# Edge tables of softplus weights, joined by predicated copies, in place of edge codes that are decoded

### What is the reference?

```python
w = jax.nn.softplus(edge_type_weights)
mask = jnp.full((N, N), -jnp.inf)
mask = mask.at[src, dst].set(w[edge_type - 1])
diag = jnp.diagonal(mask)
mask = mask.at[idx, idx].set(jnp.where(jnp.isneginf(diag), w[3], diag))
...
q = x @ wq.T + bq                       # k, v alike
q2 = (q @ wiq.T + biq)                  # k2, v2 alike, then split into 16 heads
scores = jnp.einsum('hnd,hmd->hnm', q2, k2) * scale + mask[None]
attn = jax.nn.softmax(scores, axis=-1)
```

### What was edited?

The tables now hold the weights themselves, with -1e30 for "no edge" in the first and 0 in the other two. The softplus is therefore made earlier: ScalarE does its steps in V tiles 1 to 3, VectorE finishes them in tile 5 and makes the diagonal block in tile 7, and GpSimd turns kinds into weights between its low parts of chunks 8 and 9. The first table is filled whole with "no edge"; its three diagonal blocks follow in SyncE's order behind chunk 16. Coming back, the first table lands in the mask itself, and the other two are copied over it where they are not zero.

```diff
@@ sync
-            for b in range(1, LISTS):
-                sp.dma_start(codes[b].rearrange("(m p n) -> p m n", m=NT, p=P), blank.to_broadcast([P, NT, N])
+            for b in range(LISTS):
+                fill = blank if b else no_edge
+                sp.dma_start(codes[b].rearrange("(m p n) -> p m n", m=NT, p=P), fill.to_broadcast([P, NT, N])
                              ).then_inc(codes_blank[b], 16)
-            sp.wait_ge(diag_ready, 1)
-            for m in range(NT):
-                rows_m = codes[0].rearrange("(m p n) -> p m n", m=NT, p=P)[:, m, :]
...
+            def fill_diagonal():
+                sp.wait_ge(diag_ready, 1)
+                sp.wait_ge(codes_blank[0], 16)
+                for m in range(NT):
+                    sp.dma_start(codes[0].rearrange("(m p n) -> p m n", m=NT, p=P)[:, m, m * P:(m + 1) * P], diag[:, :]
+                                 ).then_inc(codes_blank[0], 16)
...
             next_chunk(16)
+            fill_diagonal()
             load_ffn(7, 5)
@@ gpsimd
+            def edge_values():
+                parts = (VAL, NEG, SPARE, SPARE + 1)
+                pool.wait_ge(kind_ready, 1)
+                for w, to in enumerate(parts):
+                    chain.link(pool.tensor_scalar(ecol[:, to, :], ecol[:, TYP, :], float(w), ew[:, 5, w:w + 1],
+                                                  ALU.is_equal, ALU.mult))
...
-            for c in range(CIV + 2):
+            for c in range(CIV + 1):
                 low(c, c % RING)
+            edge_values()
+            low(CIV + 1, (CIV + 1) % RING)
...
                     else:
-                        pool.wait_ge(codes_blank[b], 16 * (1 if b else 3 * NT - 2))
+                        pool.wait_ge(codes_blank[b], 16 * (1 if b else 1 + NT))
...
-            for b, area in enumerate((SM[0], SM[1], mask)):
+            for b, area in enumerate((mask, SM[0], SM[1])):
@@ scalar, V stage (the same four activations leave the end of the inner V stage)
+                if s == 1:
+                    chain.step(act.activation(ew[:, 1, :], ew[:, 0, :], ACT.Abs))
+                    chain.step(act.activation(ew[:, 2, :], ew[:, 1, :], ACT.Exp, scale=-1.0))
+                elif s == 2:
+                    act.activation(ew[:, 3, :], ew[:, 2, :], ACT.Ln, bias=1.0).then_inc(soft_in, 1)
+                elif s == 3:
+                    act.activation(clip[:, 1, :], clip[:, 0, :], ACT.Exp, scale=-1.0).then_inc(soft_in, 1)
@@ vector
+                if s == 5:
+                    kind_weights()
+                if s == 7:
+                    diagonal()
...
             dve.wait_ge(code_back, 16 * LISTS)
-            chain.step(dve.tensor_tensor(mask, mask, SM[0], ALU.add))
+            later_edges(1)
             k_tile(5)
-            chain.step(dve.tensor_tensor(mask, mask, SM[1], ALU.add))
+            later_edges(2)
             k_tile(6)
-            kind = SM[0].bitcast(I32)
-            chain.step(dve.tensor_scalar(kind, mask.bitcast(I32), 21, 3, ALU.logical_shift_right, ALU.bitwise_and))
-            chain.step(dve.tensor_scalar(mask, mask, 0.0, NO_EDGE, ALU.is_equal, ALU.mult))
-            weight_of(0)
             k_tile(7)
-            weight_of(1)
-            weight_of(2)
...
             q_low(0)
-            weight_of(3)
             k_low(0)
```

More of the change, by code:

```diff
@@ L51 @@
 NO_EDGE = -1e30
+LEAST_WEIGHT = 1e-30
 QMAX = 127.0
@@ L107, in gnn_ffn @@
         diag = sb("diag", [P, P], F32)
+        apart = sb("apart", [P, P], F32)
         ew = sb("ew", [P, 8, 4], F32)
@@ L154, in gnn_ffn @@
         blank = scratch[:, 3 * C:3 * C + N].rearrange("p (a n) -> p a n", a=1)
+        no_edge = scratch[:, 2 * C + I_F:2 * C + I_F + N].rearrange("p (a n) -> p a n", a=1)
+        table_flat = [scratch[:, 2 * NT * N:3 * NT * N], scratch[:, 0:NT * N], scratch[:, NT * N:2 * NT * N]]
         gu_ps = PS[:, 2, :].bitcast(F16).rearrange("p (k i) -> p k i", k=KT)
@@ L212, in gnn_ffn @@
         diag_ready = sem("diag_ready")
+        kind_ready = sem("kind_ready")
         codes_blank = [sem(f"codes_blank{b}") for b in range(LISTS)]
@@ L385, in _ @@
                                base=0, pattern=[[-1, P]], channel_multiplier=1).then_inc(consts, 1)
-            pool.memset(scratch[:, 3 * C:3 * C + N], 0.0).then_inc(blank_ready, 1)
+            pool.memset(no_edge, NO_EDGE)
+            pool.memset(blank, 0.0).then_inc(blank_ready, 1)
             chain = Chain(pool, pool_chain)
@@ L391, in _ @@
                                base=-EC, pattern=[[-1, EC]], channel_multiplier=1).then_inc(rows_ready, 1)
-            SRC, DST, KEY, TYP, NEG, VAL = range(6)
+            SRC, DST, KEY, TYP, NEG, VAL, SPARE = range(7)
             pool.wait_ge(edges_in, 2 * 16)
@@ L403, in _ @@
             chain.step(pool.tensor_tensor(ecol[:, TYP, :], ecol[:, TYP, :], ecol[:, NEG, :], ALU.add))
[L404 to L409, removed]
+            pool.sem_inc(cols_ready, 1)
+            def edge_values():
[4 more added lines that the diff above has]
+                                                  ALU.is_equal, ALU.mult))
+                chain.join()
+                chain.link(pool.tensor_tensor(ecol[:, VAL, :], ecol[:, VAL, :], ecol[:, NEG, :], ALU.add))
+                chain.step(pool.tensor_tensor(ecol[:, SPARE, :], ecol[:, SPARE, :], ecol[:, SPARE + 1, :], ALU.add))
+                chain.step(pool.tensor_tensor(ecol[:, VAL, :], ecol[:, VAL, :], ecol[:, SPARE, :], ALU.add))
             def low(c, slot):
@@ L558, in _ @@
                 high((s + AHEAD) // STAGE, s + AHEAD, (s + AHEAD) % RING)
-                if s == 7:
+                if s == 1:
[5 more added lines that the diff above has]
+                    act.activation(clip[:, 1, :], clip[:, 0, :], ACT.Exp, scale=-1.0).then_inc(soft_in, 1)
+                elif s == 7:
                     ffn_take(0)
@@ L578, in _ @@
                                        ).then_inc(acc_free, 1)
[L581 to L584, removed]
             early(QT, CQ, BIAS_Q)
@@ L1140, in norm @@
                                   ALU.subtract, ALU.mult).then_inc(y_ready, 1)
-            dve.wait_ge(consts, 6)
-            dve.tensor_scalar(diag[:, :], ident[:, :], 1.75, None, ALU.mult).then_inc(diag_ready, 1)
             dve.wait_ge(x_in[0], 16)
@@ L1235, in low, with kind_weights, diagonal @@
                                   ALU.subtract).then_inc(w_low, 1)
+            def kind_weights():
+                dve.wait_ge(soft_in, 1)
+                chain.step(dve.scalar_tensor_tensor(ew[:, 4, :], ew[:, 0, :], 0.0, ew[:, 3, :], ALU.max, ALU.add))
+                dve.tensor_scalar(ew[:, 5, :], ew[:, 4, :], 1.0 / SCALE, LEAST_WEIGHT, ALU.mult, ALU.max
+                                  ).then_inc(kind_ready, 1)
+            def diagonal():
+                dve.wait_ge(kind_ready, 1)
+                chain.link(dve.tensor_scalar(diag[:, :], ident[:, :], 0.0, NO_EDGE, ALU.is_equal, ALU.mult))
+                chain.step(dve.tensor_scalar(apart[:, :], ident[:, :], ew[:, 5, 3:4], None, ALU.mult))
+                dve.tensor_tensor(diag[:, :], diag[:, :], apart[:, :], ALU.add).then_inc(diag_ready, 1)
             for s in range(8):
@@ L1266, in _ @@
             dve.wait_ge(soft_in, 2)
-            chain.step(dve.scalar_tensor_tensor(ew[:, 4, :], ew[:, 0, :], 0.0, ew[:, 3, :], ALU.max, ALU.add))
-            chain.step(dve.tensor_scalar(ew[:, 5, :], ew[:, 4, :], 1.0 / SCALE, None, ALU.mult))
             chain.step(dve.tensor_scalar(clip[:, 2, :], clip[:, 1, :], 1.0, None, ALU.add))
@@ L1281, in _, with later_edges @@
                 k_tile(s)
+            def later_edges(b):
+                chain.step(dve.copy_predicated(table_flat[0], table_flat[b].bitcast(I32), table_flat[b]))
             dve.wait_ge(code_back, 16 * LISTS)
-            chain.step(dve.tensor_tensor(mask, mask, SM[0], ALU.add))
+            later_edges(1)
             k_tile(5)
-            chain.step(dve.tensor_tensor(mask, mask, SM[1], ALU.add))
+            later_edges(2)
             k_tile(6)
-            kind = SM[0].bitcast(I32)
-            chain.step(dve.tensor_scalar(kind, mask.bitcast(I32), 21, 3, ALU.logical_shift_right, ALU.bitwise_and))
-            chain.step(dve.tensor_scalar(mask, mask, 0.0, NO_EDGE, ALU.is_equal, ALU.mult))
-            def weight_of(w):
-                chain.step(dve.tensor_scalar(SM[1], kind, kinds[:, w:w + 1], ew[:, 5, w:w + 1], ALU.is_equal, ALU.mult))
-                chain.step(dve.tensor_tensor(mask, mask, SM[1], ALU.add))
-            weight_of(0)
             k_tile(7)
-            weight_of(1)
-            weight_of(2)
             def q_low(t):
```

### Where does the old version spend its time?

How to read it: one execution, slowest core, us unless ns; L and a number is a source line. 1 busy time by engine, 2 the same in 40 slices (tenths; PEclk the granted TensorE clock), 3 DMA queues, 4 the chain that set the end, 5 groups by cost and what they waited for, 6 DMA issues and landing times.

```text
span 335.6 us, 6006 instructions
## 1 busy us (share of the span) xinstructions
PE 323.4 (96%) x2086; PEld 297.1 (89%) x2086; DVE 236.5 (70%) x613; ACT 183.3 (55%) x335; POOL 187.4 (56%) x250
## 2 busy tenths in 40 slices
PE   5999999999999999999799999999999999999984
PEld 5899998878999999999799999999999878887854
DVE  4857887954075554449985978879797875597864
ACT  4824258372843333333265968678595865243573
POOL 6886667456787667479946393563726757000000
PEclk9999999999999999999999999999999999999999
DMA  7997346567044434653232141303213120000005
GB/s 255 376 396 275 125 127 178 201 227 239 17 127 149 128 109 154 235 191 113 76 125 65 63 126 63 127 10 118 66 60 127 63 65 0 0 2 0 2 0 187
DMA packets 17371, 41.70 MB, mean 124 GB/s; under 512 B 3537, under 2 KB 8001, under 8 KB 17345
## 3 DMA queue, kind: packets, MB, share of 16 engines
q1 hardware_dynamic: 14432, 38.87, 34.0%
q0 software_dynamic: 2064, 1.80, 1.8%
q10 hardware_dynamic: 848, 0.70, 0.6%
HBM read 37.99 MB, written 3.37 MB: 123 GB/s over the span
## 4 chain that ended last, share of the span: by engine, by line
PE 84%; DVE 9%; ACT 2%; issue 1%; DMA 1%; POOL 1%; DVEq 0%; ACTq 0%
PE PS L744 60%; PE PS L901 5%; PE PS L889 5%; PE PS L877 4%; DVE scratch L1294 2%; PE PS L1036 2%; DVE scratch L1293 1%; PE PS L725 1%; DMA X<-in_x 1%; PE PS L1090 1%; PE PS L813 1%; PE PS L803 1%; PE PS L788 1%; PE PS L735 1%; PE PS L807 1%
## 5 line engine op out<-in xcount | busy, mean ns | idle before, releaser
L414 POOL TENSOR_TENSOR ring<-stage,ring 128x256 fp32r<-128x256 f32 x124 | 95.5, 804 | 40.6 <-ACT ring L497 39.4
L744 PE MATMUL PS<-XT,ring 128*128 128x384 f32 x528 | 93.6, 336 | 0.5 <-DVE QT L1196 0.5
L744 PEld LDWEIGHTS PS<-XT,ring 128*128 128x128 f32 x528 | 91.4, 188 | 0.9 <-issue 0.8
L431 POOL DMA_INDIRECT codes<-ecol,place x51 | 57.0, 1118 | 27.8 <-DMA codes<-ecol,place 15.2
L497 ACT ACTIVATE ring<-stage 128x1024 fp32r<-128x1024 f32 x52 | 54.3, 1057 | 7.1 <-issue 3.7
L602 ACT ACTIVATE scratch<-scratch,smx 128x384 f32<-128x384 f32 x48 | 28.9, 604 | 21.0 <-DVE smx L1316 21.0
L1234 DVE TENSOR_TENSOR ring<-stage,ring 128x1024 fp32r<-128x1024 f32 x21 | 25.6, 1225 | 16.6 <-ACT ring L497 16.6
L744 PE MATMUL PS<-QT,ring 128*128 128x384 f32 x192 | 35.6, 339 | 1.5 <-DVE Q L1303 1.5
L744 PE MATMUL PS<-AT,ring 128*128 128x384 f32 x192 | 35.2, 338 | 0.0
L744 PEld LDWEIGHTS PS<-QT,ring 128*128 128x128 f32 x192 | 33.1, 188 | 2.1 <-issue 2.1
L744 PEld LDWEIGHTS PS<-AT,ring 128*128 128x128 f32 x192 | 33.0, 188 | 1.5 <-issue 1.5
(11 more groups left out here) (201 smaller groups left out, 477.8 us busy)
## 6 DMA issues: line engine op xcount, KB each, us to landing
stage<-in_weights SPq DMA_DIRECT2D x56, 512.0 KB
V<-in_w_gate_up SPq DMA_DIRECT2D x4, 512.0 KB
scratch<-codes POOLq DMA_DIRECT2D x3, 576.0 KB, 6.9
X<-in_x SPq DMA_DIRECT2D x3, 512.0 KB, 5.0
out<-X SPq DMA_DIRECT2D x4, 384.0 KB, 2.6
codes<-scratch SPq DMA_DIRECT2D x2, 576.0 KB, 13.3
scratch<-in_w_gate_up SPq DMA_DIRECT2D x2, 512.0 KB
V<-in_w_down SPq DMA_DIRECT2D x5, 176.0 KB
```

Source lines behind the costliest of these rows:

```text
L414: ins = pool.tensor_tensor(ring[1][:, slot, piece], stage[:, slot % STAGE, piece], ring[0][:, slot, piece].bitcast(F32), ALU.subtract)
L431: pool.indirect_dma_start(codes[b].rearrange("(n a) -> n a", a=1), bass.IndirectOffsetOnAxis(ap=place[:, t:t + 1], axis=0), ecol[:, VAL, t ...
L744: ins = pe.matmul(outs, lhs[a], rhs[b], start=start and n == 0, stop=stop and n == 2, skip_group_check=True)
```

### What were the times without the change?

| what | value |
|---|---|
| device time, median of three runs | 338.96 us |
| span of the profiled execution | 335.6 us |
| TensorE matmul busy | 323.4 us (96%) |
| VectorE busy | 236.5 us (70%) |
| ScalarE busy | 183.3 us (55%) |
| GpSimd busy | 187.4 us (56%) |
| chain that ended last | TensorE 84%, VectorE 9%, ScalarE 2% |
| 51 scatters (line 431) | 57.0 us, with 27.8 us idle before them |

### Did it help?

New time over old: 1.0403, so slower.

The changed kernel takes 353.28 us, median of four runs (349.74 to 354.84), against 338.49 us of the kernel before, timed beside it: a ratio of 1.0403, 95% interval 1.0367 to 1.0439. It is slower, inside the forecast range of 345 to 358 us. The profiled execution took 354.25 us, with a span of 352.3 us against 335.6 us.

A forecast was written before the change was run, and what follows sets the result against it. TensorE, busy for 96% of the span, was taken to bound the kernel. Losing 15.6 us at K tile 7 and keeping gains of 1.5 and 0.2 us gave 14 us more, so 353; predicted 352.5 us, range 345 to 358.

The forecast's parts named there:

- The start of the scatters: Head of GpSimd's list: the first scatter waits for the late diagonal fill and starts near 74 us instead of 51.09.
- Their pace: GpSimd's scatters keep the old kernel's later pace, 1.59 us each.
- the list would make up only a part of its delay: End of GpSimd's scatters: about 19 us later, or 17 if queues are freer; about 152 to 154 instead of 135.7.
- The rival that the forecast named: Scatters at bare 1.27 us spacing, 65 us in all, end at 139: 338 us; chance of faster 0.05.
- The tables and K tile 7: Tables arrive near 163 us; after a predicated copy priced at 1.57 us, TensorE begins K tile 7 near 165.5.
- the way back: Copies back of the tables: old time kept, from 136.36 us to the first use at 145.75.
- The step that missed: TensorE from K tile 7 on: only its later start, 15.6 us, is counted as loss, with no slower tile.
- The delay of its start: TensorE at K tile 7: begins near 165.5 us instead of 149.9, losing 15.6 us.
- the wait for the old decode: TensorE's wait for VectorE at the end of the kind decoding: 1.52 us, which the change takes away.
- the table loads' 0.49 us: TensorE's wait after ScalarE's three table loads: 0.49 us, removed by moving them into gaps in the V stage.

### Why was the prediction right, and which step missed?

**The main cause.** The changed kernel is slower because its diagonal blocks now hold softplus weights and are written late, behind weight chunk 16, at the head of a serial list of scatters. The tables came back at 162.67 us instead of 145.75 us, and TensorE stood 14.40 us ahead of K tile 7. Put into the old kernel alone, that late fill took it from 339.2 to 352.9 us; taken out of the changed kernel, with a constant diagonal written at the start, it left 337.85 us. Everything else in the change together is worth about 1.3 us of gain (a ratio of 0.9968, 95% interval 0.9942 to 0.9993).

**The start of the scatters.** Forecast near 74 us, from the time at which the load of chunk 16 was issued before the change (67.48 us) and the landing time of such a fill (8.2 us). These two add up to 75.7 us, so 74 was short of the forecast's own terms; the first scatter started at 76.14 us. The last of the three blocks was issued at 69.72 us and landed 5.45 us later.

**Their pace.** Forecast 1.59 us each, the pace of the quieter part of the old list; it was 1.56 us. The last scatter went out at 154.25 us and ended at 155.22 us, past the forecast 152 to 154 us. The forecast that the list would make up only a part of its delay held: of 25.1 us at its head, 19.5 us were left at its end. The rival that the forecast named, scatters at their bare spacing of 1.27 us, was seen only in stretches, such as the last eight (145.31 to 154.25 us, seven steps).

**The tables and K tile 7.** The tables were back at 162.67 us (forecast: near 163), the first predicated copy took 1.46 us (priced at 1.57), and K tile 7 started at 164.85 us (forecast 165.5). That the tables came on time is in part luck: the list ended late, but the way back, from the issue of the copies to the first use, took 7.46 us, where the forecast carried over the old 9.39 us (136.36 to 145.75). What made it shorter was not tried.

**The step that missed.** The forecast took K tile 7 at its old length. After 14.40 us without work TensorE ran most of it at half clock: the granted clock was 0.50, that is 1.2 GHz, from 154 us, inside the wait, until past 170 us, and the tile took 6.92 us where the next took 4.16 us. That is 2.76 us that the forecast's sum did not hold. With the wait filled by 88 dummy matmuls, down to 1.73 us, the clock stayed at 1.00 (2.4 GHz) and the tile took 4.26 us. The Trainium skill, page "TensorE: Matmul & The Clock Gate", section "Part 1: The HAM clock gate", says that the gate passes either half or all of the clock, set by how busy the engine has lately been; the trace agrees, with 0.50 and 1.00 as its two levels.

**What hid the miss.** Two rows of the kernel before give the old length of a K tile and the old start of K tile 7:

```profile
153.76 4.32 PE L744 MATMUL PS<-QT,ring 128*128 128x384 f32 x24
157.92 4.33 PE L744 MATMUL PS<-AT,ring 128*128 128x384 f32 x24
```

A tile takes 4.16 us, so K tile 7 began at 149.6 us (153.76 less 4.16), where the forecast had 149.9. The delay of its start was put at 15.6 us; it was 15.25 us (164.85 less 149.6). Of these, 14.40 us are the wait. The other 0.85 us are 0.69 us by which K tile 6 ended later and 0.16 us in which its last matmul ran out (a tile shows 4.32 us in the rows, but 4.16 us to the start of the next). So in the profiled execution the projection of chunk 34, which starts three tiles after K tile 7, is late by 14.40 + 2.76 + 0.85 - 1.52 = 16.49 us by these terms, the last of which is the wait for the old decode that is gone; 16.33 us were measured, as the same run-out of 0.16 us stood ahead of that old wait, and 14 us were forecast. The median rose by 14.8 us, since the four runs spread from 349.74 to 354.84 us and the profiled one is among the longer. That the forecast of 352.5 us lies within 1 us of the median is therefore luck in part.

**New waits ahead of it.** The forecast took the table loads' 0.49 us as a gain, at no cost in the V stage. That wait is gone, but two new ones came up. Rows of the kernel after, then of the kernel before:

```profile
26.82 1.28 ACT L579 ACT_TABLE_LOAD   x1
28.22 0.56 ACT L585 ACTIVATE AT<-PS,bias 128x384 fp32r<-128x384 f32 x1
...
34.28 0.88 DVE L1243 TENSOR_SCALAR V<-V,fsc 128x352 f32<-128x352 f32 x1
...
37.91 0.40 PE L806 MATMUL PS<-rows,sel 112*128 112x128 f16 x4 [0.58 <-DVE later L1224]
```

```profile
27.67 0.58 ACT L562 ACTIVATE AT<-PS,bias 128x384 fp32r<-128x384 f32 x1 [0.90 <-PE PS L744]
...
33.74 0.40 DVE L1227 TENSOR_SCALAR V<-V,fsc 128x352 f32<-128x352 f32 x1
```

The table load for the logarithm (1.28 us) now stands in front of V tile 2's high part, which starts at 28.22 us instead of 27.67 us; VectorE's work behind it slid, and one of its passes took 0.88 us there where it had taken 0.40 us; TensorE waited 0.58 us for VectorE at 37.9 us. This wait is not steady: of four variants that keep these table loads, only the one with 88 dummies shows it again (0.42 us). About 0.5 us more came at 75.2 us, ahead of a transposition of feed-forward weights; its cause was not tried. In the changed kernel they cost nothing: the tables set the start of K tile 7, and an earlier end of K tile 6 would only have made the wait longer.

### What carries over to other kernels?

A table that depends on a late value should not carry that value at the head of a serial list: here 22.74 us of GpSimd's idle time from 53.4 us on left TensorE 14.40 us without work, some hundred microseconds later. Before moving work off the busy engine, follow what the moved work releases through each in-order queue, and add up the slack at the far end; the ten vector passes saved (eight that pick the weights, two that decode), with all else but the late fill, were worth about 1.3 us, and moving one line of SyncE's program, the fill, three chunks earlier some 11 us. When a forecast holds a long wait of TensorE, add what the first matmuls after it cost at half clock, 2.76 us here.

### What did the runs show of the hardware?

- The clock's fall and return, in waits of several lengths, most of them ahead of the 24 matmuls of K tile 7. Waits of 1.52 us (kernel before, ahead of the projection of chunk 34) and 1.73 us (88 dummy matmuls put into the wait) were followed by work at clock 1.00. After one of 2.30 us (76 dummies) the clock was still 1.00 when K tile 7 began at 163.73 us, and 0.50 from 164.2 us on; the tile took 5.82 us. With 4.68 us (the fill three chunks earlier) it took 6.57 us (154.72 to 161.29), with 13.26 us (the late fill alone in the old kernel) 7.09 us, with 14.40 us (the changed kernel) 6.92 us. A wait six times longer than another cost 1.1 us more of slow clock.
- A scatter of 128 edges has a bare spacing of 1.27 us on GpSimd, in which 0.97 us is the instruction; three lists in turn ran at 1.53 to 1.67 us a step, some steps waiting about 1 us for the last transfer of their own list.
- The two predicated copies over 128 x 1152 elements took 1.46 and 2.05 us, both while GpSimd made low parts; with the fill three chunks earlier they took 2.04 and 2.05 us, with the fill at the start 1.55 and 2.11 us. The old table add took 1.57 us. What sets the longer time was not tried.
